# Low parts of the first feed-forward's raw weights: made by GpSimd or by VectorE

### Which function is being tuned?

```python
def _L0_ffn_ref(hidden_states, Wg, bg, Wu, bu, Wd, bd, Wq, keys, down_embed, up_embed):
    ...                                             # 4 x 8 choices among 2048 experts for each token
    de = down_embed[idx]
    ue = up_embed[idx]
    w = jnp.einsum('btd,bthkd->bthk', hidden_states, de)
    w = jax.nn.silu(w) * jax.nn.softmax(scores, axis=-1)
    experts_states = jnp.einsum('bthk,bthkd->btd', w, ue)
    mlp = jax.nn.silu(hidden_states @ Wg + bg) * (hidden_states @ Wu + bu) @ Wd + bd
    return mlp + experts_states
```

### What does the change do?

The low parts of the raw weights of block 0 (`low_w1`, `low_w2`) leave VectorE's program and stand in GpSimd's, in the same order. VectorE took a gated unit's first weights as one operation of 1024 columns; GpSimd takes them as two of 512. The semaphores keep their counts.

```diff
@@ in @block.gpsimd, behind the identity, the ranks, the numbers and eps
+                def low_w1(u):
+                    pool.wait_ge(z["w1_high"], u + 1)
+                    for k in range(2 if gated(u) else 1):
+                        last = pool.tensor_tensor(w1_s[u % 4][:, 1, k, :, :], w1[u % 2][:, k, :, :],
+                                                  w1_s[u % 4][:, 0, k, :, :].bitcast(F32), ALU.subtract)
+                    last.then_inc(z["w1_low"], 1)
+
+                def low_w2(u):
+                    pool.wait_ge(z["w2_high"], u + 1)
+                    pool.tensor_tensor(w2_s[u % 4][:, 1, :], w2[u % 2][:, :], w2_s[u % 4][:, 0, :].bitcast(F32),
+                                       ALU.subtract).then_inc(z["w2_low"], 1)
+
+                low_w1(0)
+                low_w2(0)
+                low_w1(1)
+                for u in range(UNITS0):
+                    if u + 2 < UNITS0:
+                        low_w1(u + 2)
+                    if u + 1 < UNITS0:
+                        low_w2(u + 1)
@@ in @block.vector
-                def low_w1(u):
-                    k = 2 if gated(u) else 1
-                    dve.wait_ge(z["w1_high"], u + 1)
-                    dve.tensor_tensor(w1_s[u % 4][:, 1, 0:k, :, :], w1[u % 2][:, 0:k, :, :],
-                                      w1_s[u % 4][:, 0, 0:k, :, :].bitcast(F32), ALU.subtract).then_inc(z["w1_low"], 1)
-
-                def low_w2(u):
-                    dve.wait_ge(z["w2_high"], u + 1)
-                    dve.tensor_tensor(w2_s[u % 4][:, 1, :], w2[u % 2][:, :], w2_s[u % 4][:, 0, :].bitcast(F32),
-                                      ALU.subtract).then_inc(z["w2_low"], 1)
...
-                low_w1(0)
-                low_w2(0)
-                low_w1(1)
@@ in one_block, for each unit u
-                        if own and u + 2 < UNITS0:
-                            low_w1(u + 2)
-                        if own and u + 1 < UNITS0:
-                            low_w2(u + 1)
```

### What did one profiled run look like?

How to read it: one execution, slowest core, us unless ns; L and a number is a source line. 1 busy time by engine, 2 the same in 40 slices (tenths; PEclk the granted TensorE clock), 3 DMA queues, 4 the chain that set the end, 5 groups by cost and what they waited for, 6 DMA issues and landing times. The chain is left out here.

```text
span 4576.1 us, 59235 instructions
## 1 busy us (share of the span) xinstructions
PE 4275.6 (93%) x21688; PEld 3477.5 (76%) x21688; DVE 2213.8 (48%) x5600; ACT 1540.9 (34%) x3173; POOL 445.3 (10%) x494
## 2 busy tenths in 40 slices
PE   7999978799999999999999997999999966999999
PEld 4777767578888888888888885777777735888887
DVE  4444437686666666666666633344443312222222
ACT  4555534141212122221212113544554422323332
POOL 6777710000000000000000000000000000000000
PEclk8999989899999999999999998999999987999999
DMA  6455527275554646464645543000110069101000
GB/s 190 126 144 125 134 85 252 109 266 183 181 193 156 215 147 208 154 208 155 206 158 198 184 147 132 19 29 31 37 38 19 19 225 374 44 27 55 27 27 37
DMA packets 175321, 602.46 MB, mean 132 GB/s; under 512 B 23256, under 2 KB 27560, under 8 KB 146396
## 3 DMA queue, kind: packets, MB, share of 16 engines
q1 hardware_dynamic: 158812, 540.35, 34.0%
q0 software_dynamic: 13952, 50.34, 5.1%
q10 hardware_dynamic: 2304, 8.39, 0.5%
HBM read 488.85 MB, written 109.20 MB: 131 GB/s over the span
## 5 line engine op out<-in xcount | busy, mean ns | idle before, releaser
L170 PE MATMUL ff_work<-ff_xnT_s,ff_w_s 128*128 128x512 f32 x4608 | 1099.2, 392 | 1.8 <-issue 1.1
L170 PEld LDWEIGHTS ff_work<-ff_xnT_s,ff_w_s 128*128 128x128 f32 x4608 | 871.9, 190 | 184.4 <-issue 1.9
L170 PE MATMUL ff_acc<-ff_w_s,ff_hid_s 128*128 128x512 f32 x3072 | 758.2, 396 | 0.0
L170 PEld LDWEIGHTS ff_acc<-ff_w_s,ff_hid_s 128*128 128x128 f32 x3072 | 571.1, 189 | 116.4
L1581 DVE TENSOR_TENSOR ff_hid_s<-ff_hid,ff_hid_s 128x512 fp32r<-128x512 f32 x256 | 176.9, 691 | 609.5 <-ACT ff_hid_s L1493 608.4
L170 PE MATMUL ff_work<-ff_room,ff_wexp 128*128 128x512 f32 x1536 | 367.8, 390 | 1.6 <-DVE ff_room L1939 1.6
L170 PE MATMUL ff_acc<-ff_wcon,ff_room 128*128 128x512 f32 x1536 | 368.6, 390 | 0.0
L1520 ACT ACTIVATE ff_silu<-ff_work,ff_bg 128x512 f32<-128x512 f32 x128 | 88.3, 690 | 770.8 <-PE ff_work L170 770.6
L809 PE MATMUL at_mixed<-at_v,at_ptS 128*128 128x66 f32 (+5 forms) x2560 | 326.6, 275 | 17.5 <-ACT at_ptS L904 17.5
L809 PEld LDWEIGHTS at_mixed<-at_v,at_ptS 128*128 128x128 f32 (+1 forms) x2560 | 319.2, 198 | 23.2 <-ACT at_ptS L904 23.2
L170 PEld LDWEIGHTS ff_work<-ff_room,ff_wexp 128*128 128x128 f32 x1536 | 289.3, 188 | 62.2 <-issue 2.0
(11 more groups left out here) (196 smaller groups left out, 5452.8 us busy)
## 6 DMA issues: line engine op xcount, KB each, us to landing
ff_w_s<-scratch_w1s SPq DMA_DIRECT2D x112, 1024.0 KB, 4.9
ff_w_s<-scratch_w2s SPq DMA_DIRECT2D x224, 512.0 KB, 3.8
ff_w_s<-scratch_w1s SPq DMA_DIRECT2D x112, 512.0 KB, 4.0
at_bw<-in_up_w POOLq DMA_DIRECT2D x44, 512.0 KB, 5.7
at_bw<-in_down_w POOLq DMA_DIRECT2D x44, 512.0 KB, 5.6
ff_xin<-scratch_x SPq DMA_DIRECT2D x17, 1024.0 KB, 6.5
scratch_w1s<-ff_w_s SPq DMA_DIRECT2D x16, 1024.0 KB, 4.9
scratch_w2s<-ff_w_s SPq DMA_DIRECT2D x32, 512.0 KB, 5.7
```

Source lines behind the costliest of these rows:

```text
L170: last = pe.matmul(out, lhsT(x), rhs(y), start=start and k == 0, stop=stop and k == 2)
```

### How fast was the old version?

| what | value |
|---|---|
| median of 3 runs | 4593.15 us (4587.18 to 4602.12) |
| profiled execution, its own time | 4578.22 us |
| span of the profile | 4576.1 us, mean granted clock 0.966 |
| busy: TensorE (PE), VectorE (DVE) | 4275.6 us (93%), 2213.8 us (48%) |
| busy: ScalarE (ACT), GpSimd (POOL) | 1540.9 us (34%), 445.3 us (10%) |

### What was predicted before the run?

VectorE was taken to bound block 0's seven units with chunks, TensorE the rest. Some 15 us gained would give 4578 us; turns in most units made it a few microseconds more than before: 4598 us, between 4574 and 4618.

### What happened to the run time?

The kernel needs nearly the same time, 0.34% more.

The kernel after takes 4608.69 us (median of 17 runs, 4597.91 to 4612.52), the kernel before 4592.07 us (17 runs, 4583.68 to 4602.12): a ratio of 1.0034, 95% interval 1.0026 to 1.0041, so 16.6 us slower. The profiled execution after took 4608.33 us, its span 4606.5 us.

The account below looks back on a forecast made before the run.

Parts of the forecast that it names:

- within 0.3%: Outcome for the whole kernel: time within 0.3% of the kernel before, chance 0.42; faster had 0.26, slower 0.32.
- VectorE sets the pace in the units with chunks: Block 0, seven units with chunks: VectorE makes the slots, TensorE waits and is busy only 109.7 of 155 us.
- The wait of 3.77 us for the choices: Wait at the start of VectorE's line in block 0, predicted to shrink; with the 12.7 us, some 15 us gained.
- GpSimd pays 3 x 1.3 us a unit: Block 0: GpSimd's time for the moved subtractions, falling beside VectorE's slots and spreads, which read two SBUF operands.
- turns in full: Units with chunks: VectorE loses up to 3.9 us a unit for the 1.8 saved, +15 us over seven units.
- The gain of 12.7 us from a shorter VectorE line: Seven units with chunks: two weight subtractions, 1.8 us a unit, leave VectorE's line ahead of slots TensorE waits for.
- a lighter VectorE can win little: Block 0 outside the units with chunks: TensorE is already busy 77.0 of 79 us, and 99.05 of 100 behind 920 us.
- costs nothing: Block 0: GpSimd is idle and each result is wanted a unit or more later, so its own time is free.
- The strongest way to a slower kernel: Turns in full, also among the choices of the first eight units of block 0: about 4616 us.

### Why the time stayed inside the forecast range, and where the forecast missed

The main cause: GpSimd's subtractions and many of VectorE's operations on SBUF take turns. They are those with two operands in SBUF, and some small ones with one. The change takes the subtractions off VectorE's line and puts waits for them back on it: 12.3 us off and 18.3 us on in units 9 to 15. The kernel is 16.6 us slower (4608.69 for 4592.07). In block 0, units 0 to 8, in which the choices are made and used first, win 3.8 us; units 9 to 15, in which VectorE makes slots and spreads for chunks of the experts' shares and TensorE waits for them, lose 11.9; units 16 to 31 lose 7.6.

With GpSimd's subtractions only added to the kernel before, as work that nobody waits for, it was 29 us slower (4619.33 for 4589.96); with fills that read nothing in their place it was the same within its interval (4593.95, ratio 0.9993 to 1.0026). With the change's own subtractions moved by a few microseconds, into the time in which VectorE is idle, units 9 to 15 took 147.7 us in place of 158.9. Each stage is read from one profiled execution.

The prediction, 4598 us between 4574 and 4618, held the time in its range, which is 44 us wide. But it summed to a few microseconds more than before, and nearly half of the 16.6 us comes from a stage for which the sum had nothing. It gave "within 0.3%" the best chance; the measured ratio is 1.0034 (1.0026 to 1.0041). Point by point:

- **VectorE sets the pace in the units with chunks.** Shown: TensorE's waits for the slots went from 42.7 us before to 48.6 us after, as VectorE's line grew.
- **The wait of 3.77 us for the choices shrinks.** Shown: it became 2.18 us. That units 0 to 8 got 3.8 us shorter is not the wait of 3.77 us gone, though the numbers are close: the wait gave 1.6 us of it. Units 0 to 7 took 58.7 us before and 58.9 after; the rest, too, came in unit 8, which holds the wait, at a granted clock of 0.86 in place of 0.79.
- **GpSimd pays 3 x 1.3 us a unit, and in turns in full VectorE pays them too, less a part under its reads of PSUM.** Shown, with the size: in units 9 to 15 the spreads and slots grew by 18.3 us, 2.6 of the 3.9 us a unit. Against 12.3 us of subtractions gone that is +6.0 us on VectorE's line, and TensorE's idle time grew by 7.0 us (41.5 to 48.6). The Trainium skill, "SBUF — State Buffer", section "Who interferes with whom", states this contention for two SBUF inputs against a GpSimd instruction that reads SBUF, and not against one that only writes it. The traces agree: the spread took 917 ns on the mean beside the subtractions of the change, 684 beside fills.
- **The gain of 12.7 us from a shorter VectorE line, 1.8 us in each of seven units.** The term that was too large, in two ways. With zeros written for the low parts (VectorE's line short, GpSimd reading nothing) units 9 to 15 took 147.6 us, as before. First, TensorE idled only 6.5 us less: just four of the seven units, those with five chunks, have a slot wait behind the subtractions, and these waits went from 3.63, 3.58, 3.58 and 2.90 us to 1.85, 1.84, 1.84 and 1.24. Second, TensorE was busy 7.1 us more for the same matmuls, at a granted clock of 0.84 before and 0.77 then, more of the stage at the lower of its two levels, 1.2 and 2.4 GHz. In this stage the waits that went did not bring their length back.
- **In units 16 to 31 "a lighter VectorE can win little", and GpSimd's own time "costs nothing".** The step that failed. The sum had turns in the units with chunks only, and nothing for a VectorE line that gets longer here; units 16 to 31 lost 7.6 us (90.5 to 98.1), nearly half of the result. TensorE was busy 90.50 of 90.53 us there before, but VectorE was busy 74.9 of them, and after the change 84.1 of 98.1. It was the reads here too: with fills added the stage took 90.7 us, with subtractions added 102.1. The groups of VectorE in units 16 to 31 after,

```profile
L1608 DVE TENSOR_TENSOR ff_hid<-ff_shares,ff_silu 128x512 f32<-128x512 f32 x16 | 19.8, 1236 | 0.0
...
L1640 DVE TENSOR_SCALAR ff_rank<-ff_pick 128x32 uint32<-128x32 uint32 x4 | 5.2, 1290 | 0.0
```

and the same two operations before, show it:

```profile
L1596 DVE TENSOR_TENSOR ff_hid<-ff_shares,ff_silu 128x512 f32<-128x512 f32 x16 | 11.0, 686 | 0.0
...
L1628 DVE TENSOR_SCALAR ff_rank<-ff_pick 128x32 uint32<-128x32 uint32 x4 | 0.7, 174 | 0.0
```

The product of shares and SiLU went from 686 to 1236 ns, 8.8 us in sum. An operation on 32 columns with one operand, made for the next block's choices, went from 174 to 1290 ns; it and two more of its kind grew by 11.9 us in sum. Against both, 19.9 us of subtractions had left VectorE. In the timeline after, VectorE's line runs late by more than the two units that TensorE has in hand:

```profile
978.00 1.29 POOL L1569 TENSOR_TENSOR ff_w_s<-ff_w,ff_w_s 128x512 fp32r<-128x512 f32 x1
...
978.12 1.20 DVE L1657 TENSOR_SCALAR ff_spot<-ff_expert 128x32 uint32<-128x32 f32 x1
...
982.37 0.69 DVE L1593 TENSOR_TENSOR ff_hid_s<-ff_hid,ff_hid_s 128x512 fp32r<-128x512 f32 x1
...
983.20 4.55 PE L170 MATMUL ff_acc<-ff_w_s,ff_hid_s 128*128 128x512 f32 x12 [2.75 <-DVE ff_hid_s L1593]
```

TensorE waits 2.75 us for a low hidden part, and its next 12 matmuls take 4.55 us, not 2.88: over the 3.4 us behind the wait the granted clock was 0.50. Of the 7.6 us that the stage lost, 5.1 are TensorE's idle time and 2.5 its busy time.

The strongest way to a slower kernel in the prediction, about 4616 us, put the extra turns among the choices of the first eight units. They were there (three small operations of the choices took 0.82 to 0.96 us on the mean, not 0.18 to 0.19), but more than that had left VectorE's line (busy 66.6 us in units 0 to 8 before, 63.2 after), and the stage got shorter.

What stays open: how much of the 4.9 us by which TensorE's busy time grew in units 9 to 15 (105.5 to 110.4) belongs to the turns. With the subtractions moved into the idle time the busy time was longer still, 112.7 us. Nor does any run show why the granted clock is lower in the kernels in which TensorE waits less.

### What carries over to other kernels?

An idle engine is free only for work that does not meet another's reads: before moving an elementwise operation to GpSimd, look at what VectorE runs in those microseconds, and count every operation with two SBUF operands beside it, and small ones with one, as waiting for GpSimd's. Count it in every stage the moved work reaches, also where TensorE is the limit and VectorE has a sixth of its time left. Before multiplying a wait by the number of units, look in how many of them it occurs. And in a stage of waits with the clock below full, take the price of a wait from the whole stage, idle and busy, not from the wait alone.

### What did the runs show of the hardware?

- The turns went one by one, and back-to-back work on either side did not keep the other out: in one unit with chunks three VectorE operations of 0.42, 0.68 and 0.42 us met three subtractions of GpSimd, and each ended some 0.3 to 0.6 us behind its subtraction (the three took 1.32, 1.75 and 1.48 us). The set that follows in the same unit, with GpSimd through, took its 0.42 and 0.68 us again.
- A small operation paid as much as a large one: a `tensor_scalar` on 32 columns of one SBUF operand, 174 ns before, took 1290 ns on the mean of four beside the subtractions in units 16 to 31. The Trainium skill, "SBUF — State Buffer", section "Who interferes with whom", lists `tensor_scalar` among the operations that can contend with GpSimd, with conditions, and `tensor_reduce` as one that never does on trn2. The traces agree: two reductions of 512 columns, one from PSUM and one from SBUF, stayed at 685 to 686 ns in every run.
- Beside fills the small operations were not free either: the same `tensor_scalar` took up to 505 ns, 177 at most before. A reduction to 4 columns grew too, from 179 to 368 ns on the mean in units 0 to 8; where it grew, it ended together with the operation ahead of it, as at 728.13 us, so that its record may hold the wait of that one.
- Less waiting came with a lower clock: in units 9 to 15, 41.5 us of TensorE's idle time before the change went with a granted clock of 0.84, and 35.0 us with 0.77 in two kernels alike (zeros for the low parts, and the subtractions moved into VectorE's idle time).
